# A selective-scan layer with a block-quantized MLP: bias and tap rows made by TensorE from columns, and work of the last scans moved between engines

### What is the reference?

```python
xn = layernorm(x)                                   # x: 4 x 512 x 128
x_in, z = split(xn @ W_in)                          # 256 channels each
x_conv = silu(causal_depthwise_conv(x_in, conv_w, 4 taps) + conv_b)
Bm, Cm = split(x_conv @ W_x)                        # 16 states each
dt = softplus(x_conv @ W_dt + b_dt);  A = -exp(A_log)
h[t] = exp(dt[t] * A) * h[t-1] + dt[t] * x_conv[t] * Bm[t]      # 256 channels x 16 states
y[t] = sum_n h[t, :, n] * Cm[t, n]
s = ((y + x_conv * D) * silu(z)) @ W_out
q(v): blocks of 32 share an exponent, 3 bits of mantissa
g = silu(q(gelu(q(xn) @ q(w_fc).T + b_fc)) @ q(w_proj).T + b_proj)
out = x + s * g
```

### What was edited?

The taps and all biases come as columns of one small tile (`cols`), loaded on ScalarE's queue, and TensorE transposes each broadcast column into a row block in PSUM (`spread_column`); the 256 KB of repeated taps and the rows for K=1 matmuls are gone. The taps' multiply moves from GpSimd to VectorE, between `variance(1)` and `normalise(1)`, and the first copy of `xnT` on ScalarE now comes ahead of `deviation(1)`. B's rows are projected behind the two `p_dt` products instead of ahead of them. State 4 joins the states whose product ScalarE makes; `scale` of the first of them comes one decay later, and the copies of C and the weighing of state 9 come two scans later.

```diff
-FILL = 18
+FILL = (9, 7)
...
-A_COLS = {"w_in": DI, "taps": NH * TAPS, "conv_b": NH, "d_skip": NH, "carry": 1, "a_log": NS, "b_dt": NH}
+C_COLS = {"taps": NH * TAPS, "conv_b": NH, "d_skip": NH, "carry": 1, "a_log": NS, "b_dt": NH, "b_fc": KC, "b_proj": 1}
...
-R_COLS = {"b_fc": HID, "b_proj": DM}
...
-ACT_STATES = (0, 1, 2, 3)
+ACT_STATES = (0, 1, 2, 3, 4)
...
-WEIGH_OUT = {10: 9, 14: 14}
+WEIGH_OUT = {12: 9, 14: 14}
 PROJ_PE = 4
...
-C_ACT = {9: 0, 13: 1}
-SCALED_ACT = {4: 0, 7: 1, 8: 2, 9: 3}
+C_ACT = {11: 0, 13: 1}
+SCALED_ACT = {5: 0, 7: 1, 8: 2, 9: 3, 10: 4}
 
...
-            sp.dma_start(wa[:, :], wa_d).then_inc(ld_wa, 16)
-            sp.dma_start(wt[:, :], wt_d).then_inc(ld_wt, 16)
+            sp.dma_start(win[:, :], win_d).then_inc(ld_win, 16)
...
-            sp.dma_start(rows[:, :], rows_d).then_inc(ld_rows, 16)
...
-            pool.wait_ge(ld_wa, 16)
-            pool.wait_ge(ld_wt, 16)
-
-            pool.wait_ge(s_xn, TB)
-            pool.tensor_tensor(wk[:, :, :], win[:, 0:P].unsqueeze(1).broadcast_to([P, TAPS, P]),
-                               wt[:, :].rearrange("p (k d) -> p k d", k=TAPS), ALU.mult).then_inc(s_wk, 1)
...
+            pool.wait_ge(ld_cols, 16)
...
-            act.dma_start(b_dt_rows[0:1, :], b_dt_d).then_inc(ld_b_dt, 16)
+            act.dma_start(cols[:, :], cols_d).then_inc(ld_cols, 16)
...
             deviation(0)
+            copy_xnT(0)
             deviation(1)
-            copy_xnT(0)
...
+
+            v.wait_ge(ld_win, 16)
+            v.wait_ge(p_taps, 1)
+            v.tensor_tensor(wk[:, :, :], win[:, 0:P].unsqueeze(1).broadcast_to([P, TAPS, P]),
+                            ps[:, TAPS_T, :].rearrange("p (k d) -> p k d", k=TAPS), ALU.mult).then_inc(s_wk, 1)
             normalise(1)
...
 
+            def spread_column(dst, column, start):
+
+                return pe.matmul(dst, column.broadcast_to([P, P]), ident[:, :], is_transpose=True, start=start, stop=False,
+                                 skip_group_check=True)
+
 
             pe.wait_ge(s_ones, 1)
-            fill(FILL, T)
+            fill(FILL[0], T)
+            pe.wait_ge(s_ident, 1)
+            pe.wait_ge(ld_cols, 16)
+            for k in range(TAPS):
+                mm = spread_column(ps[:, TAPS_T, k * P:(k + 1) * P], taps[:, 0, k:k + 1], k == 0)
+            mm.then_inc(p_taps, 1)
+
+            for a in range(TB):
+                for j in range(NH):
+                    spread_column(ps[:, DT_LEAD[a], j * P:(j + 1) * P], b_dt[:, j:j + 1], j == 0)
+            fill(FILL[1], T)
...
             turn_x(0)
-
-            pe.wait_ge(s_fill, 1)
-            pe.wait_ge(ld_b_dt, 16)
-            for a in range(TB):
-                pe.matmul(ps[:, DT_LEAD[a], 0:DTB], ones[:, :], b_dt_rows[:, :], start=True, stop=False)
-            pe.wait_ge(ld_wa, 16)
+            pe.wait_ge(ld_win, 16)
             project_in(0)
             pe.wait_ge(s_pad, 1)
             pe.wait_ge(s_wk, 1)
...
-            project_rows(B_ROWS, wxb, p_b)
             for j in range(NH):
                 for k in range(NH):
                     mm = pe.matmul(ps[:, DT[j], 0:T], wdtb[:, k, j * P:(j + 1) * P], xc[:, k, own],
                                    start=(k == 0), stop=(k == NH - 1))
                 mm.then_inc(p_dt, 1)
+
+            project_rows(B_ROWS, wxb, p_b)
...
             for k in range(TB):
-                pe.matmul(ps[:, FC[k], :], ones[0:1, :], b_fc, start=True, stop=False)
-                pe.matmul(ps[:, FC[k], :], xqT[:, k, :], wqT[:, 0, :], start=False, stop=True).then_inc(p_fc, 1)
+                for c in range(KC):
+                    spread_column(ps[:, FC[k], c * P:(c + 1) * P], b_fc[:, c:c + 1], c == 0)
+                pe.matmul(ps[:, FC[k], :], xqT[:, k, :], wqT[:, 0, :], start=False, stop=True,
+                          skip_group_check=True).then_inc(p_fc, 1)
...
             add_scaled(2)
+            turn_state(4)
...
                  [hq[:, a, c * P:(c + 1) * P] for a in range(TB) for c in range(KC)]).then_inc(p_hqT, 1)
+            add_scaled(4)
             for n in POOL_STATES[:PROJ_PE]:
                 add(n)
             pe.wait_ge(s_hqT, 1)
             for a in range(TB):
                 dst = ps[:, FFN, a * DM:(a + 1) * DM]
-                pe.matmul(dst, ones[0:1, :], b_proj, start=True, stop=False)
+                spread_column(dst, b_proj, True)
                 for c in range(KC):
-                    mm = pe.matmul(dst, hqT[:, a, c, :], wqT[:, 1, c * P:(c + 1) * P], start=False, stop=(c == KC - 1))
+                    mm = pe.matmul(dst, hqT[:, a, c, :], wqT[:, 1, c * P:(c + 1) * P], start=False, stop=(c == KC - 1),
+                                   skip_group_check=True)
             mm.then_inc(p_proj, 1)
             for n in POOL_STATES[PROJ_PE:POOL_TURNED]:
                 add(n)
-                if n + 1 in OWN_STATES:
-                    add(n + 1)
+                if n - 2 in OWN_STATES:
+                    add(n - 2)
             pe.wait_ge(s_hc, len(OWN_STATES) - 1)
```

More of the change, by code:

```diff
@@ L69 @@
 HID_DVE = 3
-WEIGH_OUT = {10: 9, 14: 14}
+WEIGH_OUT = {12: 9, 14: 14}
 PROJ_PE = 4
 WP_ACT, LEFT_B_ACT, HQ_ACT = 5, 6, 14
-C_ACT = {9: 0, 13: 1}
-SCALED_ACT = {4: 0, 7: 1, 8: 2, 9: 3}
+C_ACT = {11: 0, 13: 1}
+SCALED_ACT = {5: 0, 7: 1, 8: 2, 9: 3, 10: 4}
 def build_program():
     nc = bass.Bass("TRN2", target_bir_lowering=False, num_devices=N_CORES)
-    a_at, a_width = columns(A_COLS)
+    c_cols, c_width = columns(C_COLS)
     d_at, d_width = columns(D_COLS)
     z_at, z_width = columns(Z_COLS)
-    r_at, r_width = columns(R_COLS)
     x_d = nc.dram_tensor("x_seq", [P, 2 * TB * DM], F32, kind="ExternalInput").ap()
-    wa_d = nc.dram_tensor("wa", [P, a_width], F32, kind="ExternalInput").ap()
-    wt_d = nc.dram_tensor("wt", [P, TAPS * P], F32, kind="ExternalInput").ap()
+    win_d = nc.dram_tensor("w_in", [P, DI], F32, kind="ExternalInput").ap()
+    cols_d = nc.dram_tensor("cols", [P, c_width], F32, kind="ExternalInput").ap()
     wd_d = nc.dram_tensor("wd", [P, d_width], F32, kind="ExternalInput").ap()
@@ L89, in build_program @@
     wz_d = nc.dram_tensor("wz", [P, z_width], F32, kind="ExternalInput").ap()
-    b_dt_d = nc.dram_tensor("b_dt_row", [1, DTB], F32, kind="ExternalInput").ap()
-    rows_d = nc.dram_tensor("rows", [1, r_width], F32, kind="ExternalInput").ap()
     out_d = nc.dram_tensor("out", [T, DM], F32, kind="ExternalOutput").ap()
@@ L102, in sem @@
             return ctx.enter_context(nc.semaphore(name))
-        wa = sb("wa_s", [P, a_width])
-        wt = sb("wt_s", [P, TAPS * P])
+        win = sb("win_s", [P, DI])
+        cols = sb("cols_s", [P, c_width])
         wd = sb("wd_s", [P, d_width])
@@ L110, in build_program @@
         wz = sb("wz_s", [P, z_width])
[L111 to L118, removed]
+        taps = cols[:, c_cols["taps"]].rearrange("p (h k) -> p h k", h=NH)
+        conv_b = cols[:, c_cols["conv_b"]]
+        d_skip = cols[:, c_cols["d_skip"]]
+        carry = cols[:, c_cols["carry"]]
+        a_log = cols[:, c_cols["a_log"]]
+        b_dt = cols[:, c_cols["b_dt"]]
         wdtb = wd[:, d_at["w_dtb"]].rearrange("p (h n) -> p h n", h=NH)
@@ L123, in build_program @@
         wout = wz[:, z_at["w_out"]].rearrange("p (h n) -> p h n", h=NH)
-        b_dt_rows = sb("b_dt_rows", [P, DTB])
-        b_fc = rows[:, r_at["b_fc"]]
-        b_proj = rows[:, r_at["b_proj"]]
+        b_fc = cols[:, c_cols["b_fc"]]
+        b_proj = cols[:, c_cols["b_proj"]]
         ident = sb("ident", [P, P])
         identb = sb("identb", [P, P], BF16)
-        ones = sb("ones", [P, P])
         warm = sb("warm", [P, T], BF16)
@@ L197, in build_program @@
         ld_x = [sem("ld_x0"), sem("ld_x1")]
-        ld_wa, ld_wt, ld_wd = sem("ld_wa"), sem("ld_wt"), sem("ld_wd")
-        ld_wf, ld_wp, ld_wz, ld_rows, ld_b_dt = (
-            sem("ld_wf"), sem("ld_wp"), sem("ld_wz"), sem("ld_rows"), sem("ld_b_dt"))
+        ld_win, ld_cols, ld_wd = sem("ld_win"), sem("ld_cols"), sem("ld_wd")
+        ld_wf, ld_wp, ld_wz = sem("ld_wf"), sem("ld_wp"), sem("ld_wz")
         ld_b = [sem(f"ld_b{n}") for n in range(NS)]
@@ L209, in build_program @@
         s_dtu_own, s_dbu, s_hc_pool = sem("s_dtu_own"), sem("s_dbu"), sem("s_hc_pool")
-        s_xmg, s_ones, s_zeros = sem("s_xmg"), sem("s_ones"), sem("s_zeros")
+        s_xmg, s_ones = sem("s_xmg"), sem("s_ones")
         s_v, s_eps, s_pad, s_var, s_xn = sem("s_v"), sem("s_eps"), sem("s_pad"), sem("s_var"), sem("s_xn")
@@ L233, in build_program @@
             sem("p_after"), sem("p_wqT"), sem("p_xqT"), sem("p_fc"), sem("p_state"), sem("p_left"))
-        p_turned = sem("p_turned")
+        p_turned, p_taps = sem("p_turned"), sem("p_taps")
         p_c, p_yT, p_y, p_z, p_hqT, p_proj, p_out = (
@@ L239, in build_program @@
         XN_T, AFTER = 0, 0
+        TAPS_T = 6
         IN, CONV = (1, 6), (2, 7)
@@ L316, in _ @@
         def _(pool):
-            pool.memset(ones[:, :], 1.0).then_inc(s_fill, 1)
```

(47 more changed lines are left out.)

### Where does the old version spend its time?

How to read it: one execution, slowest core, us unless ns; L and a number is a source line. 1 busy time by engine, 2 the same in 40 slices (tenths; PEclk the granted TensorE clock), 3 DMA queues, 4 the chain that set the end, 5 groups by cost and what they waited for, 6 DMA issues and landing times.

```text
span 62.0 us, 1193 instructions; the slowest of 8 cores (60.0 to 62.0 us)
## 1 busy us (share of the span) xinstructions
PE 55.0 (89%) x290; PEld 34.8 (56%) x290; DVE 48.6 (78%) x88; ACT 43.6 (70%) x81; POOL 42.0 (68%) x39
## 2 busy tenths in 40 slices
PE   0999949999999797999999999999999986999910
PEld 0775447888888633444323335436577775994900
DVE  2148598686579999999899988289897999997450
ACT  0470842549778999999999994789999899805000
POOL 3700362003998999999999999999999979900000
PEclk9999999999999999999995579999999999999999
DMA  0596995000015555555103555550000000000002
GB/s 0 149 81 176 336 327 210 12 0 0 5 62 192 198 180 178 177 176 177 33 0 121 192 182 175 171 170 5 0 11 0 0 0 0 0 5 0 0 0 85
DMA packets 5258, 5.87 MB, mean 95 GB/s; under 512 B 386, under 2 KB 4611, under 8 KB 5252
## 3 DMA queue, kind: packets, MB, share of 16 engines
q1 hardware_dynamic: 5106, 5.74, 31.3%
q10 hardware_dynamic: 146, 0.07, 0.4%
HBM read 2.00 MB, written 0.13 MB: 34 GB/s over the span
## 4 chain that ended last, share of the span: by engine, by line
PE 55%; ACT 14%; issue 8%; DMA 7%; DVE 6%; POOL 2%; SPq 2%; ACTq 0%; DVEq 0%; POOLq 0%
PE ps L850 23%; DMA wt_s<-wt 7%; PE ps L759 6%; ACT ps L457 5%; PE ps L897 4%; ACT scaled L480 3%; PE ps L873 3%; DVE hs L646 3%; PE ps L786 3%; PE ps L801 3%; POOL wk L335 2%; ACT L429 2%; ACT hqT L511 2%; PE ps L976 1%; PE ps L946 1%
## 5 line engine op out<-in xcount | busy, mean ns | idle before, releaser
L680 DVE TENSOR_TENSOR_SCAN hs<-ps,dbu 128x512 f32<-128x512 f32 x16 | 18.7, 1210 | 2.4 <-ACT ps L457 2.0
L850 PE MATMUL ps<-hs,lead_b 128*8 128x256 f32 x64 | 16.1, 409 | 0.7 <-DVE hs L646 0.7
L371 POOL TENSOR_TENSOR dbu<-dtu,b_all 128x1024 f32<-128x1024 f32 x7 | 16.2, 2366 | 0.0
L385 POOL TENSOR_TENSOR hs<-hs,c_all 128x512 f32<-128x512 f32 x9 | 11.2, 1272 | 0.5 <-DVE hs L680 0.4
L850 PEld LDWEIGHTS ps<-hs,lead_b 128*8 128x8 f32 x64 | 5.8, 95 | 10.0 <-issue 3.9
L457 ACT ACTIVATE ps<-dts,aneg 128x510 f32<-128x510 f32 x16 | 10.6, 674 | 0.0
L435 ACT ACTIVATE decay<-ps,aexp 128x512 f32<-128x512 f32 x16 | 9.4, 733 | 0.1
L646 DVE TENSOR_TENSOR hs<-decay,ps 128x1024 f32<-128x1024 f32 (+1 forms) x9 | 9.3, 1095 | 0.0
L738 PE MATMUL ps<-warm 128*128 128x256 bf16 x18 | 4.0, 418 | 1.6 <-DVE warm L537 1.6
L759 PE MATMUL ps<-xnT,wk 128*128 128x256 f32 x16 | 4.0, 383 | 0.8 <-POOL wk L335 0.8
L897 PE MATMUL ps<-ident,hs 128*128 128x128 f32 x40 | 4.7, 273 | 0.0
(11 more groups left out here) (136 smaller groups left out, 96.9 us busy)
## 6 DMA issues: line engine op xcount, KB each, us to landing
b_all<-b_rows SPq DMA_DIRECT2D x16, 128.0 KB
c_all<-c_rows SPq DMA_DIRECT2D x12, 128.0 KB
wd_s<-wd SPq DMA_DIRECT2D x1, 528.0 KB, 6.0
xt<-x_seq SPq DMA_DIRECT2D x2, 128.0 KB, 2.2
wt_s<-wt SPq DMA_DIRECT2D x1, 256.0 KB, 4.5
wf_s<-wf SPq DMA_DIRECT2D x1, 256.0 KB, 3.9
wp_s<-wp SPq DMA_DIRECT2D x1, 256.0 KB, 6.2
wz_s<-wz SPq DMA_DIRECT2D x1, 256.0 KB, 6.3
```

What stands on the lines that cost most here:

```text
L371: pool.tensor_tensor(dbu[:, n, :, :], dtu[:, :, :].unsqueeze(1).broadcast_to([P, 2, NH, T]), b_all[:, n, :].unsqueeze(2).broadcast_to([P, ...
L385: pool.tensor_tensor(hs[:, n, :, :], hs[:, n, :, :], c_all[:, n, :].unsqueeze(1).broadcast_to([P, NH, T]), ALU.mult).then_inc(s_hc_pool, 1)
L680: v.tensor_tensor_scan(flat(hs[:, n, :, :]), ps[:, DECAY_BANK[n % len(DECAY_BANK)], :], flat(dbu[:, n, :, :]), 0.0, ALU.mult, ALU.add).the ...
L850: mm = pe.matmul(ps[0:GROUP, STATE[g], 0:DI], lead_b[:, a, n * GROUP:(n + 1) * GROUP], weighed[:, n, a * DI:(a + 1) * DI], start=(n % GROU ...
```

### What were the times without the change?

| | |
|---|---|
| time, median of 3 runs | 63.69 us (63.05 to 65.02) |
| the profiled execution: its own time | 63.56 us |
| its span (slowest core, core 3) | 62.0 us, so 1.56 us lie outside the span |
| spans of cores 0 to 3 | 61.7, 60.6, 61.9, 62.0 us at a mean granted clock of 0.972, 1.000, 0.972, 0.972 |
| spans of cores 4 to 7 | 60.0, 60.0, 60.4, 60.5 us at 1.000, 0.993, 1.000, 1.000 |
| busy on core 3 | PE 55.0, DVE 48.6, ACT 43.6, POOL 42.0 us |
| mean of a scan (DVE), of a product on GpSimd (POOL) | 1210 ns, 1272 ns |
| granted clock of core 3 from 34 to 42 us | 0.86 (core 4: 1.00) |

### Faster or slower?

The edit cost 3.0% of the run time.

The kernel with the change takes 65.28 us (median of 20 runs, 64.95 to 68.41). Beside it the kernel before took 64.37 us (63.05 to 65.12). The ratio is 1.030, with an interval of 1.025 to 1.034: the change makes the kernel about 3% slower, where 62.6 us was forecast. The ratio is that of the fast runs of the two kernels (their medians differ by 1.9 us), and the execution profiled here, 68.34 us, is one of three slow ones of the kernel with the change, slow through its core 0 alone.

What follows compares the result with a forecast made beforehand. Three engines (VectorE, GpSimd, ScalarE) share the limit. Full-clock cores end about 1.0 us later (60.0 to 61.0), core 3 about 1.0 earlier (62.0 to 61.0); plus 1.56 us between span and time gives 62.6 us, range 61.2 to 64.2.

Steps and rivals of the forecast that it cites:

- the last scans: End of the kernel: last decay, Silu table and product of C and silu(z) move about 1.6 us later before the early gain.
- the two terms that it names: ScalarE in the last scans: about 0.8 us for state 4's product and an estimated 1.3 us idle for state 9's weighing.
- State 4's two scaled copies: Last scans: state 4's product takes 1.27 us from GpSimd and gives ScalarE, which has no slack, about 0.8 us.
- The wait for state 9's weighing: ScalarE, last scans: the copy of C for state 14 waits for that weighing, two scans later, an estimated 1.3 us idle.
- this way to a loss: Last scans: waits on ScalarE and VectorE add up and hqT comes late, five products queued behind it: 64.5 us.
- 0.6 us gained at the start: Start, up to the first weighing: convolution begins about 1.3 us earlier, of which 0.6 us is counted as gain.
- the taps' multiply: Start: on VectorE, fed by a transposed column, it ends near 7.1 us, so the convolution begins about 1.3 us earlier.
- B's rows behind the products for dt: Start: B's copy (16.17 us), behind four more matmuls, hardly moves; quantizing w_proj still fills VectorE to the weighing at 20.66 us.
- The middle: Middle scans: TensorE saves an estimated 1.0 us on biases and core 3 loses a 1.41 us wait; full-clock cores gain nothing.
- The bias of the first MLP product: Middle, TensorE: two bias matmuls of 1.09 us become four transposes each, four taking 0.61 us; an estimated 1.0 us saved.
- a wait of 1.41 us before state 5's scan: Middle, VectorE on half-clock core 3: moving the product that waits for a turned state behind decay 5 removes this wait.

### Why was the prediction wrong?

The forecast was 62.6 us in a range of 61.2 to 64.2; the kernel took 65.28 us.

**The main cause: the last scans cost about 2.5 us, not 1.6.** The forecast had the mechanism, the list of work that ScalarE goes through in the last scans (it makes decay n, which scan n on VectorE needs), and mis-sized it. It had the product of C and silu(z) move by 1.6 us before the start's gain, though the two terms that it names, 0.8 and 1.3 us, add up to 2.1; nothing is said of what takes off the rest. Counted from the first weighing, the product came at 32.1 us before and 34.7 us after, 2.6 us later. From the first weighing to the end, a core at full clock took 39.7 us before and 42.0 us after. With the last scans alone put back as they were, the kernel took 62.50 us, 0.967 of before, and that length was 39.5 us again: without this part there was no loss. On ScalarE the last decay came 29.1 us behind the first weighing before and 31.9 us after. These are the terms of that delay:

- State 4's two scaled copies, about 0.7 us. They were foreseen (0.8 us).
- The wait for state 9's weighing ahead of the second copy of C: 1.59 us, against 0.16 us before, so 1.4 us more; 1.3 us was foreseen. With state 9 weighed one scan earlier, and nothing else changed, the wait was 0.48 us and the kernel 0.995 of before.
- The wait for state 4 to be transposed: 0.74 us. This term was missing. TensorE comes to that transpose only behind the projection of z (1.03 us) and the sum of an earlier state (1.02 us), so ScalarE, done with decay 10, stood still. The same delay showed as 0.78 us on VectorE before scan 11.

VectorE then had nothing to hide it with: it waited 1.55 us for silu(z), which stands behind the last decay and a table load. Neither half explains the loss by itself. With only state 4's product back on GpSimd, the wait for the weighing grew to 2.26 us and 0.9 us of the trace's length came back; with only the weighing earlier, 1.2 us did.

The forecast had named this way to a loss, at 64.5 us: waits on ScalarE and VectorE that add up, and a late hqT with five products queued behind it. The waits did add up, and the copy of hqT began 31.0 us behind the first weighing instead of 28.2 us, so TensorE stood still for 2.12 us ahead of it on core 3, against 0.70 us on core 4 before. But the products behind it did not set the end on core 3: the chain that ended last ran through silu(z), its product with C and the last scan, and before the change, on core 4, through hqT and those products.

**The step that failed outright: 0.6 us gained at the start.** The first weighing began at 21.27 us on core 3, where it had begun at 20.66 us: 0.6 us later. The forecast followed the taps' multiply. That part was right: the weights were ready at 7.22 us on core 3 (7.1 foreseen; the old multiply ended at 8.46). But another wait ended later. TensorE had to transpose the broadcast columns and run the second group of warming matmuls, seven of them, before it came to x's transposes, which began at 7.03 us instead of 5.70 us, and the copy of x and both projections hang on those. The convolution began at 8.67 us, against 8.60 us before. The forecast never asked what the work added on TensorE ahead of x would hold.

On cores 4, 5 and 6 the convolution did begin early, at 7.4 to 7.7 us (8.3 to 8.6 us on the same cores before), but the first weighing came only 0.1 to 0.3 us earlier. What makes these cores differ is TensorE's rate. The seven bf16 matmuls, on core 3 and then on core 4, from the timelines of the changed kernel:

```profile
5.53 1.70 PE L722 MATMUL ps<-warm 128*128 128x256 bf16 x7
```

```profile
5.12 0.93 PE L722 MATMUL ps<-warm 128*128 128x256 bf16 x7
```

The same work takes 1.8 times as long on core 3. Since the slowest core sets the time, a gain on three cores alone brings nothing.

**B's rows behind the products for dt: a loss of 0.63 us, counted as neutral.** The forecast said that B's copy would hardly move and that the quantizing of w_proj behind it fills VectorE up to the first weighing. By that nothing was left to gain there, and still it counted 0.6 us. Without the earlier start the copy moved from 16.17 to 17.47 us on core 3, and the quantizing with it. dt came earlier for nothing, as VectorE, not ScalarE's decays, set the start of the weighing. With B's rows put back ahead, the stretch from the convolution to the weighing fell from 12.60 to 11.97 us.

**The middle: its sizes came, its cause is not shown.** The bias of the first MLP product fell from 1.09 to 0.62 us per group, as forecast. Cores at full clock gained nothing by it, as forecast too: the fifth scan began 17.31 us behind the first weighing before (core 4) and after (core 3). The forecast also had a wait of 1.41 us before state 5's scan, seen on a core at half clock, go away because state 4's decay is no longer followed by a product that waits for a transposed state; its figures for core 3 (62.0 to 61.0 us, with 1.6 us later and 0.6 us earlier) hold 2.0 us for this. The wait was gone, and 1.7 us with it, but so was the half clock there. Before, three of eight cores fell to it between 33 and 37 us; of the 56 cores in the profiles of the kernel with the change and of its six variants none was at half clock between 32 and 40 us. With the last scans put back, and with them the old place of that product, scans 4 to 7 ran as one block as well. So the gain came with the clock, and whether the moved product would have helped a core at half clock was not tested.

**The sum of the slowest cores.** Before, core 3: weighing at 20.66 us and 41.3 us from there, of which 1.7 us belong to the stretch at half clock (39.6 at full clock). After, core 7: 21.39 us and 42.0 us. So +0.7 at the start, +2.4 in the last scans and -1.7 from the clock give +1.4 us of span (62.0 to 63.4); the measured ratio of times is 1.030, 1.9 us, and the remaining 0.5 us is not accounted for by one profile of each. After, the half clock fell in another place (53 to 56 us on cores 4 to 6, for 0.8 us, and 57 to 61 us on core 0); the last section has what TensorE did ahead of it. That the old stretch vanished is what the traces show; why is open. What decides on which cores TensorE is slow in the first 7 us is open too: with 14 of the 16 warming matmuls put ahead of the columns, and no gap, three cores stayed slow, with the convolution at 8.3 to 8.5 us.

### What carries over to other kernels?

Where two engines feed each other in order, follow the whole list of the fuller one for every item that is added, with the time at which each of its inputs is made: here the product that was added cost ScalarE 0.7 us, and the waits that came with it and with the later weighing 2.2 us. When a wait is taken away at the start, name the next one that ends there: a faster producer is worth nothing while what it meets comes later, and work that is put on an engine "while it idles" moves all that stands behind it in that engine's list. On a chip with eight cores, look at the start of each of them, since a gain must reach the slowest.

### What did the runs show of the hardware?

TensorE's rate in the first microseconds differs from core to core in one execution, and the granted clock does not tell it: it reads 1.00 from 5 to 9 us on core 0, where the seven bf16 matmuls took 1.70 us (from 6.12 us on), and 1.00 on core 4 from 5 to 6 us, where they took 0.93 us. Only the durations of equal rows show it. The Trainium skill ("TensorE: Matmul & The Clock Gate", Part 1) has the engine begin at half of its 2.4 GHz and says that the moment of the change varies between runs of one kernel. The traces here agree on the start: the first nine bf16 matmuls took 2.08 us on every core, 0.23 us each, against 0.13 us each of the seven on core 4. The variation they show is one between the cores of one execution (after, the columns' eight transposes took 1.71 us on core 4, 1.62 us on core 5 and 1.94 us on the six others).

A slow start can last much longer than the first product. On core 0 of after, TensorE's timeline has

```profile
8.88 1.19 PE L753 MATMUL ps<-xnT,win_s 128*128 128x256 f32 x2 [0.63 <-ACT xnT L383]
9.86 1.91 PE L758 MATMUL ps<-xnT,wk 128*128 128x256 f32 x4
```

where core 3 took 0.67 and 1.02 us. Its first four products of the convolution were not done before 11.8 us, B's rows were copied at 20.23 us, and the core's span is 66.8 us. In the profiled execution without the seven warming matmuls three of eight cores began in that way, and that kernel took 1.039 of before.

The half clock near the end goes with a pause of TensorE. Its line at that pause, on core 4 after and on core 0 of the kernel with state 9 weighed one scan earlier:

```profile
52.12 0.29 PE L726 MATMUL ps<-ident,cols_s 128*128 128x128 f32 x1 [2.12 <-ACT hqT L491]
```

```profile
51.40 0.29 PE L726 MATMUL ps<-ident,cols_s 128*128 128x128 f32 x1 [1.00 <-ACT hqT L491]
```

On core 4 the granted clock then fell to 0.50, the lower of the two levels (1.2 and 2.4 GHz), from 53 to 56 us. In the five profiled kernels in which TensorE waited 2.1 to 2.6 us for hqT, two to four of eight cores had such a stretch behind the wait, and the others had the same wait without one. In the three in which it waited 0.7 or 1.0 us, the kernel before among them, no core had one there before its work was done. That the wait is the cause is not shown, as no run changed it alone.
